# A decoder kernel: which result a bank's next product waits for, a router in two pieces, low-rank products in two rounds

### Which function is being tuned?

```python
def ternary(x, w1, w2, w3):            # w quantised to -1, 0, 1
    return (sigmoid(x @ q(w1).T) * (x @ q(w2).T)) @ q(w3).T

def zone(x):                           # 8 experts of 256 units, all computed
    inh = sigmoid(x @ Wr / temperature)
    dist = abs(inh - 1 / e)
    w = exp(-dist / 0.1) * in_zone(inh)
    fb = top2(exp(-dist / 0.3)) / its_sum
    w = where(sum(w) < 1e-8, fb, w) / sum
    for the first 2 experts: Wg += Ga @ Gb; Wu += Ua @ Ub; Wd += Da @ Db
    return sum(w[e] * ((silu(x @ Wg[e]) * (x @ Wu[e])) @ Wd[e]))

def top4(x):                           # 16 experts of 176 units and a shared one
    p = softmax(x @ gate); keep the 4 largest
    return sum(p[e] * expert[e](x)) + sigmoid(x @ sgate) * shared(x)
```

### What was edited?

Up products of step q wait for the multiplication that last read their banks (two steps earlier), no longer for the final hidden tile; the first two wait for none. The router's `dve_third` is cut in two, `dve_third` and `dve_fourth`; for later groups they stand after chunks 9 and 10, and the transposes and the copy of the coefficients come one chunk later. The six low-rank products and their additions to the weights come in two rounds of three, in banks 4, 6 and 7; the first round stands before the first up product, the second between the first and the second, and the wait for both moves to the first coefficients.

```diff
@@ gated_experts, TensorE
-                if q == J - first:
-                    router.pe_adapted(pe)
-                pe.wait_ge(h_ready, q + 1)
+                if q >= 2:
+                    pe.wait_ge(au_ready, q - 1)
...
+            router.pe_adapt(pe, 0)
             up(0)
+            router.pe_adapt(pe, 1)
             up(1)
             router.pe_turn(pe, 0)
+            router.pe_adapted(pe)
             coefficients(0)
...
-                if j == 11 and g + 1 < NG:
+                if j == 12 and g + 1 < NG:
                     router.pe_turn(pe, g + 1)
@@ gated_experts, ScalarE
-                    if j == 13:
+                    if j == 14:
                         router.act_copy(act, g + 1)
@@ gated_experts, VectorE
             router.dve_second(dve, 0)
+            router.dve_adapt(dve, 0)
             router.dve_third(dve, 0)
-            router.dve_adapt(dve)
+            router.dve_adapt(dve, 1)
+            router.dve_fourth(dve, 0)
...
                     if j == 9:
                         router.dve_third(dve, g + 1)
+                    if j == 10:
+                        router.dve_fourth(dve, g + 1)
@@ Top4Router.dve_third is cut ahead of its match_replace, and
@@ ZoneRouter.dve_third ahead of picked * fsum; the rest is dve_fourth
@@ ternary_ffn, TensorE
-                pe.wait_ge(s["h_ready"], q + 1)
+                if q >= 2:
+                    pe.wait_ge(s["m_ready"], q - 1)
@@ ZoneRouter
-    def low_bank(self, m, e):
-        return self.c.bank[(0, 1, 2, 3, 6, 7)[m * self.NL + e]]
+    def low_parts(self, n):
+        return [(i // self.NL, i % self.NL, self.c.bank[b]) for i, b in zip(range(3 * n, 3 * n + 3), (4, 6, 7))]
...
-    def pe_low(self, pe):
+    def pe_adapt(self, pe, n):
         F = self.F
         pe.wait_ge(self.low_loaded, 32)
-        for m in range(3):
-            for e in range(self.NL):
-                for k in range(DC):
+        if n:
+            pe.wait_ge(self.adapted, n)
+        for m, e, bank in self.low_parts(n):
+            for k in range(DC):
...
         last.then_inc(self.low_ready, 1)
-        pe.wait_ge(self.adapted, 1)
 
     def pe_adapted(self, pe):
-        pe.wait_ge(self.adapted, 1)
+        pe.wait_ge(self.adapted, 2)
...
-    def dve_adapt(self, dve):
+    def dve_adapt(self, dve, n):
...
-        dve.wait_ge(self.low_ready, 1)
+        dve.wait_ge(self.low_ready, n + 1)
         dve.wait_ge(self.weights.loaded, self.weights.count)
-        for m, weight in enumerate(self.experts):
-            for e in range(self.NL):
+        for m, e, bank in self.low_parts(n):
```

More of the change, by code:

```diff
@@ L729, in pe_begin @@
         pe.wait_ge(self.weights.loaded, self.weights.count)
+    def pe_adapt(self, pe, n):
+        pass
     def pe_adapted(self, pe):
         pass
-    def dve_adapt(self, dve):
+    def dve_adapt(self, dve, n):
         pass
@@ L805, in dve_third, with dve_fourth @@
         link.after(nc.vector.memset(top[:, :, TOP:8], self.STAND_IN))
+        link.restart()
+    def dve_fourth(self, dve, g):
+        nc, E = self.c.nc, self.E
+        left, rest, top = self.left, self.rest, self.top
+        link = Chain(dve, self.chain)
         for i in range(GB):
@@ L1070, in pe_begin, with pe_adapt @@
         pe.wait_ge(self.gate_loaded, 32)
-    def pe_low(self, pe):
+    def pe_adapt(self, pe, n):
         F = self.F
         pe.wait_ge(self.low_loaded, 32)
-        for m in range(3):
-            for e in range(self.NL):
-                for k in range(DC):
-                    last = self.c.nc.tensor.matmul(self.low_bank(m, e)[:, k * F:(k + 1) * F],
-                                                   self.down3[:, m, e, k * P:(k + 1) * P], self.up3[:, m, e, :],
-                                                   start=True, stop=True)
+        if n:
+            pe.wait_ge(self.adapted, n)
+        for m, e, bank in self.low_parts(n):
+            for k in range(DC):
+                last = self.c.nc.tensor.matmul(bank[:, k * F:(k + 1) * F],
+                                               self.down3[:, m, e, k * P:(k + 1) * P], self.up3[:, m, e, :],
+                                               start=True, stop=True)
         last.then_inc(self.low_ready, 1)
-        pe.wait_ge(self.adapted, 1)
     def pe_adapted(self, pe):
-        pe.wait_ge(self.adapted, 1)
+        pe.wait_ge(self.adapted, 2)
     def pe_logits(self, pe, g):
@@ L1094, in pe_logits @@
         last.then_inc(self.lg_ready, 1)
-        if g == 0:
-            self.pe_low(pe)
     def pe_turn(self, pe, g):
@@ L1137, in dve_begin, with dve_adapt @@
         link.restart()
-    def dve_adapt(self, dve):
+    def dve_adapt(self, dve, n):
         nc, F = self.c.nc, self.F
         link = Chain(dve, self.chain)
-        dve.wait_ge(self.low_ready, 1)
+        dve.wait_ge(self.low_ready, n + 1)
         dve.wait_ge(self.weights.loaded, self.weights.count)
-        for m, weight in enumerate(self.experts):
-            for e in range(self.NL):
-                place = weight[:, :, e * F:(e + 1) * F] if m < 2 else weight[:, e * DC:(e + 1) * DC, :]
-                last = nc.vector.tensor_tensor(
-                    place, place, self.low_bank(m, e)[:, :].rearrange("p (k f) -> p k f", k=DC), ALU.add)
+        for m, e, bank in self.low_parts(n):
+            weight = self.experts[m]
+            place = weight[:, :, e * F:(e + 1) * F] if m < 2 else weight[:, e * DC:(e + 1) * DC, :]
+            last = nc.vector.tensor_tensor(place, place, bank[:, :].rearrange("p (k f) -> p k f", k=DC), ALU.add)
         link.after(last)
@@ L1196, in dve_third, with dve_fourth, spread @@
         link.after(nc.vector.reciprocal(fsum, fsum))
+        link.restart()
+    def dve_fourth(self, dve, g):
+        nc, E = self.c.nc, self.E
+        w, picked = self.w, self.picked
+        wsum, fsum, none = self.wsum, self.fsum, self.none
+        def spread(v):
+            return v[:, :].unsqueeze(2).to_broadcast([P, GB, E])
+        link = Chain(dve, self.chain)
         link.after(nc.vector.tensor_tensor(picked, picked, spread(fsum), ALU.mult))
```

### Where does the old version spend its time?

The page is one execution under the profiler, slowest core; times in us unless marked ns, Lnnn a source line. Parts: engine busy times, 40 slices in busy tenths (PEclk is TensorE's granted clock), DMA queues, the critical chain, the costliest instruction groups (busy, mean ns, idle before and its releaser), DMA issues. The chain is left out here.

```text
span 4773.7 us, 49541 instructions
## 1 busy us (share of the span) xinstructions
PE 3822.6 (80%) x15318; PEld 2371.0 (50%) x15334; DVE 2689.7 (56%) x5959; ACT 1596.7 (33%) x3986; POOL 166.9 (3%) x231
## 2 busy tenths in 40 slices
PE   6770766664998999989979976677668888899998
PEld 4440432222665666656655543344445545555555
DVE  4549358886776776767733346767535522223322
ACT  3331122233554545545511112256524411111111
POOL 0000000001000000000000000000000000000000
PEclk8875887776999999999989988778888878799999
DMA  1000010000000000000000000000000020000000
GB/s 51 0 0 20 8 71 0 0 0 35 1 1 2 1 1 1 1 1 36 15 26 1 0 18 0 0 21 0 1 24 0 0 93 0 0 0 1 0 1 18
DMA packets 9911, 53.91 MB, mean 11 GB/s; under 512 B 4180, under 2 KB 4581, under 8 KB 7272
## 3 DMA queue, kind: packets, MB, share of 16 engines
q1 hardware_dynamic: 9560, 49.23, 2.7%
q10 hardware_dynamic: 144, 2.10, 0.1%
HBM read 49.23 MB, written 2.10 MB: 11 GB/s over the span
## 5 line engine op out<-in xcount | busy, mean ns | idle before, releaser
L586 PE MATMUL bank<-x_cols,arena 128*128 128x512 f32 x1408 | 643.0, 600 | 17.4 <-DVE arena L677 13.5
L586 PEld LDWEIGHTS bank<-x_cols,arena 128*128 128x128 f32 x1408 | 268.5, 193 | 286.6 <-issue 262.3
L3052 PE MATMUL bank<-arena 128*128 128x512 f32 x768 | 367.8, 602 | 47.3 <-DVE arena L3356 26.9
L677 DVE TENSOR_TENSOR arena<-arena,bank 128x512 f32<-128x512 f32 x176 | 121.2, 689 | 497.6 <-PE bank L595 497.4
L639 ACT ACTIVATE arena<-bank 128x512 f32<-128x512 f32 x176 | 105.0, 598 | 780.2 <-PE bank L586 780.2
L616 PE MATMUL bank<-arena 128*128 128x256 f32 x1408 | 332.3, 378 | 0.0
L616 PEld LDWEIGHTS bank<-arena 128*128 128x128 f32 x1408 | 267.0, 190 | 90.4 <-issue 57.0
L1465 PE MATMUL bank<-arena,ident 128*128 128x512 f32 x256 | 170.8, 802 | 136.8 <-DVE arena L1615 136.7
L3121 PE MATMUL bank<-arena,xs 128*128 128x256 f32 x1024 | 248.7, 386 | 0.4 <-DVE xs L3326 0.3
L3224 ACT ACTIVATE arena<-bank,arena 128x128 f32<-128x128 f32 x512 | 181.3, 367 | 192.2 <-DVE arena L3386 192.2
L3062 PE MATMUL bank<-arena 128*128 128x512 f32 x384 | 203.1, 611 | 45.9 <-ACT arena L3213 35.3
(11 more groups left out here) (433 smaller groups left out, 7180.5 us busy)
## 6 DMA issues: line engine op xcount, KB each, us to landing
arena<-in_L1x_wproj SPq DMA_DIRECT2D x1, 4096.0 KB, 11.9
arena<-in_L_wg SPq DMA_DIRECT2D x1, 3584.0 KB
arena<-in_L_wu SPq DMA_DIRECT2D x1, 3584.0 KB
arena<-in_L_wd SPq DMA_DIRECT2D x1, 3584.0 KB
arena<-in_L_w SPq DMA_DIRECT2D x3, 768.0 KB
arena<-in_ctx ACTq DMA_DIRECT2D x1, 2048.0 KB, 12.3
x_rows<-in_x SPq DMA_DIRECT2D x1, 2048.0 KB, 12.1
arena<-in_L_ffn_proj SPq DMA_DIRECT2D x2, 1024.0 KB
```

Source lines behind the costliest of these rows:

```text
L586: last = nc.tensor.matmul(c.bank[bank + q % 2][:, :], weight[:, k, lo:lo + P], c.xT[:, k, g * GT:(g + 1) * GT], start=k == 0, stop=k == DC ...
L677: nc.vector.tensor_tensor(h[:, q % 2, :], au[:, q % 2, :], c.bank[4][:, :], ALU.mult)\
L3052: last = nc.tensor.matmul(c.bank[m % 2][:, :], w[:, k, :], src[:, k, :], start=k == 0, stop=k == DC - 1)
```

### What were the times without the change?

| what | value |
| --- | --- |
| median of 3 runs | 4761.51 us (4760.37 to 4768.65) |
| profiled execution, its own time | 4775.41 us |
| its span | 4773.7 us |
| TensorE matmuls (PE) busy | 3822.6 us, 80% |
| VectorE (DVE) busy | 2689.7 us, 56% |
| ScalarE (ACT) busy | 1596.7 us, 33% |
| mean granted TensorE clock | 0.875 |

### What happened to the run time?

The kernel now needs 0.93% less time.

The kernel after takes 4720.29 us (median of 4, 4718.43 to 4725.86) against 4765.08 us before (median of 4): 44.8 us less, a ratio of 0.9907 with a 95% interval of 0.9892 to 0.9922, that is 37 to 51 us.

What follows compares the result with a forecast made beforehand. The prediction took TensorE's order of work, with gaps, to bound the ternary and zone stages where the change acts. It summed 24 + 3 + 6 = 33 us, giving 4728 us, range 4717 to 4745.

Steps and rivals of the forecast that it cites:

- The mis-sized term: Ternary stage: with up waiting on the product that read its banks, 24 us of the 30.0 us of waits are won.
- The idle row: Profile's TensorE waits: ternary up waits for the low half, 30.0 us over 22 of 24 tiles; zone experts 13.5 us.
- The three boundaries between groups of tokens: Ternary stage: the residual's add still holds the down product at three group boundaries, about 1 us each.
- The zone stage's start: Zone stage, before the first up: two rounds let it overlap the router, but the second delays the last part; 3 us.
- The zone stage's later waits: Zone stage's gated experts: 6 us of the later waits won, eased also by the router in two pieces.
- the step that failed: Zone stage's gated experts: the same wait as in the ternary stage costs most of 13.5 us.
- The feared way to slower: Zone start in series, residual's add stalling down products, idle gaps keeping TensorE's lower clock: 20 us, 4780 us; slower 0.03.

### Why was the prediction right, and where its sizes were not?

**The time.** 4728 us were forecast, 33 us below before, with 4717 to 4745 as range; 4720.29 us were measured, 44.8 us below and near the fast end of the range. Direction, range and main cause held; the sum, 24 us in the ternary stage and 3 and 6 us in the zone stage, was too small, above all in its first term.

**The main cause** is the ternary stage's wait. TensorE's up product waited for the low half of an earlier hidden tile, a chain of gate, multiplication, rounding and subtraction behind the former up product, although its banks had been read a step earlier (the hidden tile is split into a rounded high half and the remainder, the low half). With that one wait changed and nothing else, the stage fell from 139.5 to 105.9 us and the kernel by 34 us (25 to 43); with all of the change but that wait, the stage stayed at 139.5 us and the kernel won 9 to 20 us. The Trainium skill, page "Perfetto Trace Analysis", section "Matmuls", wants independent matmul groups to rotate through PSUM banks, so that the emptying of one overlaps the matmuls of the next. The kernel before rotated its banks already, and the traces show what the wait then decides: with the same banks a step took 4.12 us with the wait on the later result and 2.80 us with the wait on the reader of the bank.

**The mis-sized term: the ternary stage, where 24 us of the 30.0 us that TensorE waited were to be won.** It was 33.6 us: 26.6 us less idle time (139.50 - 85.82 = 53.68 us before, 105.90 - 78.85 = 27.05 after), near the forecast, and 85.82 - 78.85 = 7.0 us less time in which matmuls were busy, which the forecast put at nothing. Two things were missed.

- The idle row is less than what a wait costs. It counted 1.06 us a step, from the modelled end of the last matmul to the next start; the step itself shrank by 4.12 - 2.80 = 1.32 us, since in a stream the next up starts 0.12 us behind the start of the last down matmul, whose modelled length is 0.28 us, and behind a gap the second matmul starts 0.34 us after the first instead of 0.23. The Trainium skill, page "Perfetto Trace Analysis", section "Summary: the profiler window per engine type", says that TensorE's reported end is an estimate; the trace agrees in this difference.
- The three boundaries between groups of tokens were forecast as a loss of about 1 us each, the residual's add holding the down product. That add held it once, for 0.5 us. The steps with the transposes of the former group were instead those that won most each: TensorE waited 2.5 to 2.6 us for the low half there, and three of the four up products behind such gaps ran with their matmuls 0.43 us apart, the lower clock level. The three steps around one such place took 3483.63 - 3465.46 = 18.17 us before and 3443.12 - 3431.62 = 11.50 us after; one group later they took 19.50 and 11.50 us. These six steps gave 14.7 of the 33.6 us.

**The zone stage's start, forecast at 3 us for the two rounds.** With one round of low-rank products put back alone the stage took 389.6 instead of 386.2 us: 3.4 us. This term was right.

**The zone stage's later waits, forecast at 6 us, most of it from the same new wait, with the router's cut as an aid.** The three waits were 7.6 us; the part of the stage behind its first down product fell by 361.1 - 352.7 = 8.4 us. The size was near by luck, for the attribution was wrong: the step that failed is the one that gave these waits to the new wait. With the old wait put back alone in the expert stages that part took 352.8 us, 0.1 more (the whole stage 0.5); with the router in one piece again and the new wait kept it took 360.9 us, 8.2 more, of which 1.7 us are one up product at the lower clock level. In a usual zone step VectorE is idle for 2.96 and 1.04 us, 4.0 us in all, and the final hidden tile is ready 0.77 us before TensorE needs it, so there is no wait to shorten. What stopped TensorE was a router part of 6.1 us in one piece, which does not fit into those 4.0 us and delays the multiplication itself; its two pieces of 2.8 and 3.2 us fit. That the idle row named the final hidden tile as releaser was true, but it was late because of what VectorE did ahead of it.

**The feared way to slower**, second round, additions and router in series, did not come: the second round ran at the upper clock level (granted 1.00) in 2.86 us, the first at the lower one (0.50) in 5.46, and the first coefficients, with which the expert steps begin, came 24.2 us into the stage, before 30.2.

The pieces of the zone stage sum to 3.4 + 8.2 + 0.5 = 12.1 us of its 14.8. The kernel with the ternary wait alone, whose zone code is that of before, had 398.8 us there instead of 401.0, with its first three up products 2.1 us shorter, so most of what is left is the clock of one execution and not the change. 33.6 + 12.1 = 45.7 us lies inside the measured 37 to 51.

### What carries over to other kernels?

Let a product that overwrites a bank wait for the instruction that last read it, not for the end of the chain that starts there; the later result belongs to the product that uses it. Price such a wait by the distance of starts, with and without a gap, and by what the matmuls behind the gap cost, not by the idle column. And when a wait names a result of a busy engine, look at what that engine did just before: cut or spread work that does not fit into its idle time of one step. Here no change of the wait replaced that: the cut was worth 8.2 us and the wait 0.5.

### What did the runs show of the hardware?

An untouched stretch moved with the granted clock: from the end of the ternary stage to the top-4 stage, six kernels of this study and the kernel before took 584 to 587 us, but the one whose ternary up waits for the high half took 599.2 us, with a granted clock of 0.74 in its second and 0.80 in its fifth 100 us, where the kernel after had 0.81 and 0.83. Its matmuls were busy 508.1 us there against 492.9, about the whole difference. It is one execution, and why the clock was lower there is open. Differences of a few microseconds between single runs are therefore no evidence here, while the ternary stage repeated itself to 0.1 us in five of the traces.
